# Expert weights in the transposed input's buffer, loaded in five portions during the last attention batches

## The chip, the cores and the metric

One core of a Trainium2 chip runs the whole program in a single launch. The metric is the device time of one execution in microseconds. The engines are TensorE (PE in the profile, its weight loads PEld), VectorE (DVE), ScalarE (ACT), GpSimd (POOL) and SyncE (SP, SPq where it issues DMAs); sixteen DMA engines carry all transfers.

## The reference

An input x of 32 batches, 256 tokens and 128 features is normalised per token. Attention with 16 heads of 8 features, a causal mask and relative positions clipped to 2 gives s. A mixture of experts on the same normalised tokens gives g, and the output is x + s * g:

```python
xn = _layernorm(x, axis=-1)
s = _L0_attn_ref(xn, W_q, b_q, W_k, b_k, W_v, b_v, W_o, b_o, rel_k_table, rel_v_table)
# _L0_ffn_ref, with 8 experts of which each token takes the 2 with the highest gate:
h1 = jax.nn.relu(jnp.einsum('th,ehf->etf', xt, w1) + b1[:, None, :])
out_e = jnp.einsum('etf,efh->eth', h1, w2) + b2[:, None, :]
out = jnp.einsum('eth,te->th', out_e, mask)
g = _silu(out)
x = x + s * g
```

w1 is 8 x 128 x 512 and w2 is 8 x 512 x 128, in float32: 256 KB each per expert.

## The kernel before

The program has three blocks, each with its own instruction streams for the five engines; a block ends when all its engines have reached its end, and only then does the next one begin.

The first block (lines 219 to 486) normalises x, writes the normalised tokens to DRAM (`xn_dram`), turns them into `xnT`, which has the features on the partitions (2 + 64 * 128 = 8,194 columns), and works out which tokens go to which expert and to which of 72 tiles of 256 slots.

The second block, `attention`, runs over the 32 batches, software-pipelined: the body for b (from -3 to 33) does the projections of batch b+3, the stacks of b+2, the maxima of b+1, exponentials and values of b, and the output of b-1 and b-2. It is unrolled in full. ScalarE copies the columns of batch b+4 out of `xnT` at L850 and counts that in `xb_done`; nothing later reads them. SP's stream per body is, in this order: a row of maxima for the second half of batch b (L646), a wait until the slots of batch b-1 have been scattered, `load_stage(b)` (L638, two DMAs), the stack loads q_st and k_st for the first half of batch b+2 (L634), the row of maxima for the first half of batch b+1 (L646), and the stack loads for the second half of b+2. TensorE needs a stack at L1094 (maxima) and the row of maxima at L1114 (exponentials). POOL scatters the normalised tokens of batch b into the experts' slots with four indirect DMAs (L728), and waits for all of them at the block's end (L740). VectorE's last work is the output at L980.

The third block, `experts`, loads all weights into `w_all` (8 x 1,156 columns), each expert's row being w1 (512 columns), w2 (512), b1 (4) and b2 (128). SP issues one DMA for all of w1 (L1301), eight for w2 (L1303) and one for b2 (L1305), 4,608 KB in all, and then the slots of the 72 tiles, eight tiles ahead (L1312). VectorE waits for all weights, adds b1 (L1411) and copies, for each tile, its expert's row to one of four `w_cur` (L1420). TensorE transposes the slots (L1354) and multiplies by w1 (L1364) and w2 (L1376); POOL scatters the results to DRAM (L1340). At the end they are read back (L1324), gated and added (L1444 to L1455), and stored (L1329). An order written out by hand fixes each engine's stream; queues are first in, first out on each engine's instruction stream.

Of the kernel before, what the change touches and what calls it, by code (L numbers as in the profile page):

```python
# [6 lines left out]
F32 = mybir.dt.float32  # L7
# [18 lines left out]
P = 128  # L26
S = 256
E = 128
# [4 lines left out]
FFN = 512  # L33
NEXP = 8
FC = FFN // P
# [13 lines left out]
Q_PARTS = [0, 0, 0, 1, 1, 2]  # L49
K_PARTS = [2, 0, 1, 0, 1, 0]  # L50
LEAD = NEAR - 1
MAXROW = PROD + len(Q_PARTS) * D
ROWS = MAXROW + 3

# [42 lines left out]
def program(nc, x, W_q, b_q, W_k, b_k, W_v, b_v, W_o, b_o, rel_k, rel_v, gate_w, gate_b,  # L97
            w1, b1, w2, b2, c, out):
    NB = x.shape[0]
    NT = NB * TT  # L100
# [4 lines left out]
    x_t = x.rearrange("b (t p) e -> p (b t) e", p=P)  # L105
    out_t = out.rearrange("b (t p) e -> p (b t) e", p=P)

    with ExitStack() as ctx:
        def sb(name, shape, dt=F32):
            return ctx.enter_context(nc.sbuf_tensor(name, shape, dt))  # L110
# [6 lines left out]
        attn_all = sb("attn_all", [P, NT, E])  # L117
        ident = sb("ident", [P, P])
# [7 lines left out]
        tile_expert = sb("tile_expert", [P, NTILE], U32)  # L126
        pad_pos = sb("pad_pos", [P, PADS], U32)
        pad_dest = sb("pad_dest", [P, PADS], U32)
        turned = ctx.enter_context(ExitStack())
        xnT = turned.enter_context(nc.sbuf_tensor("xnT", [P, LEAD + NT * P], F32))  # L130

        def sb_up_to_1(name, shape, dt=F32):
            return turned.enter_context(nc.sbuf_tensor(name, shape, dt))
# [355 lines left out]
        with ExitStack() as c1:  # L489
            attention(nc, c1, NB, RS, xnT, attn_all, wqkv, wo, ident, ident_bf, bo_row,  # L490
                      b_q, b_k, b_v, rel_k, rel_v, c, xn_dram, xd, pos_all, dest_all, pad_pos, pad_dest,
                      (q_st, k_st, near_mask, bias_col, rk_col, bv_col, rv_all, heads, cst_in))


        turned.close()
        with ExitStack() as c2:
            experts(nc, c2, NT, x_t, attn_all, tile_expert, ident, b1_sb, w1, w2, b2, xd, out_t)


def attention(nc, ctx, NB, RS, xnT, attn_all, wqkv, wo, ident, ident_bf, bo_row, b_q, b_k, b_v, rel_k, rel_v, c,  # L500
              xn_dram, xd, pos_all, dest_all, pad_pos, pad_dest, loaded):
    def sb(name, shape, dt=F32):
        return ctx.enter_context(nc.sbuf_tensor(name, shape, dt))

# [121 lines left out]
    with nc.Block() as block:  # L626
        @block.sync
        def _(sp):
            def stack(half, v):
                hs = slice(half * HH, (half + 1) * HH)  # L630
                rows = slice(half * P // 2, (half + 1) * P // 2)
                for w, st in enumerate((q_st[v], k_st[v])):
                    src = parts_dram[v][w, :, rows, :].rearrange("c (d h) q -> c d (h q)", d=D)
                    sp.dma_start(st[PROD:MAXROW, hs, :].rearrange("r h q -> r (h q)"), src).then_inc(stack_in[v][half], 16)  # L634

            def load_stage(n):
                for s in range(TOPK):
                    sp.dma_start(stage[:, s, :, 0:E], xn_dram[:, bass.ds(n * TT, TT), :]).then_inc(staged, 16)  # L638

            def body(at, on):  # L640
                b, u, hb, _ = at(0)

                def rows_of_max(k, half):
                    n, v, hn, _ = at(k)
                    sp.wait_ge(mT_cp, n * 2 + half + 1)
                    sp.dma_start(q_st[v][MAXROW:ROWS, half * HH:(half + 1) * HH, :], max_T[half][:]).then_inc(mrow_in[half], 16)  # L646

                if on[0]:
                    rows_of_max(0, 1)
                    if on[-1]:  # L650
                        sp.wait_ge(scattered, b * 64)
                    load_stage(b)
                if on[2]:
                    n, v, hn, _ = at(2)
                    if on[0]:
                        sp.wait_ge(exp_ps, b * NS + 3)
                    sp.wait_ge(parts_out[v][0], hn * 16 + 16)
                    stack(0, v)
                if on[1]:
                    rows_of_max(1, 0)  # L660
                if on[2]:
                    n, v, hn, _ = at(2)
                    if on[0]:
                        sp.wait_ge(exp_ps, b * NS + 6)
                    sp.wait_ge(parts_out[v][1], hn * 16 + 16)
                    stack(1, v)

            pipeline(sp, body)

        NSTK = 2 * 16  # L670
# [555 lines left out]
            pipeline(pe, body)  # L1226


def experts(nc, ctx, NT, x_t, attn_all, tile_expert, ident, b1_sb, w1, w2, b2, xd, out_t):
    def sb(name, shape, dt=F32):  # L1230
        return ctx.enter_context(nc.sbuf_tensor(name, shape, dt))

    def sem(name):
        return ctx.enter_context(nc.semaphore(name))
# [8 lines left out]
    GT = NT // OUT_G  # L1243
    HELD = OUT_G // 2

    W2, B1, B2 = FFN, FFN + FC * E, FFN + FC * E + FC
    WIDTH = B2 + E
    w_all = sb("w_all", [P, NEXP, WIDTH])
    w_cur = [sb(f"w_cur{i}", [P, WIDTH]) for i in range(4)]
    slots = [sb(f"slots{i}", [P, TS, E + 1]) for i in range(RING)]  # L1250
    y_sb = [sb(f"y_sb{i}", [P, TS, E]) for i in range(RING)]
# [7 lines left out]
    ps_h = [[bank(f"ps_h{i}{j}") for j in range(2)] for i in range(2)]  # L1259
    ps_y = [bank(f"ps_y{i}") for i in range(2)]  # L1260

    w_in = sem("w_in")
    b1_cp = sem("b1_cp")
    x_in = sem("x_again_in")
    slots_in = [sem(f"slots_in{i}") for i in range(RING)]
# [32 lines left out]
    with nc.Block() as block:  # L1298
        @block.sync
        def _(sp):  # L1300
            sp.dma_start(w_all[:, :, 0:W2], w1.rearrange("e p f -> p e f")).then_inc(w_in, 16)  # L1301
            for e in range(NEXP):
                sp.dma_start(w_all[:, e, W2:B1].rearrange("p (c n) -> p c n", n=E),  # L1303
                             w2[e].rearrange("(c p) n -> p c n", p=P)).then_inc(w_in, 16)
            sp.dma_start(w_all[:, :, B2:], b2[None, :, :].to_broadcast([P, NEXP, E])).then_inc(w_in, 16)  # L1305

            def body(at, on):
                if on(2):
                    n, u, q = at(2)
                    if on(2 - RING):  # L1310
                        sp.wait_ge(y_out[u], q * 32)
                    sp.dma_start(slots[u][:], xd.rearrange("(n p) e -> p n e", p=P)[:, bass.ds(n * TS, TS), :]  # L1312
                        ).then_inc(slots_in[u], 16)

            pipeline(sp, body)
            sp.dma_start(x_all[:], x_t).then_inc(x_in, 16)
            for i in range(RING):
                sp.wait_ge(y_out[i], NTILE // RING * 32)
            for g in range(OUT_G):
                ts = slice(g * GT, (g + 1) * GT)  # L1320
                if g >= HELD:
                    sp.wait_ge(summed, g - HELD + 1)
                for s, dst in enumerate((y_first[:, ts, :], y_second[:, g % HELD * GT:(g % HELD + 1) * GT, :])):
                    sp.dma_start(dst, yd[s * N:(s + 1) * N, :].rearrange("(t p) e -> p t e", p=P)[:, ts, :]  # L1324
                                 ).then_inc(y_in[g], 16)
            for g in range(OUT_G):
                ts = slice(g * GT, (g + 1) * GT)
                sp.wait_ge(fin, g + 1)
                sp.dma_start(out_t[:, ts, :], x_all[:, ts, :]).then_inc(out_done, 16)  # L1329
            sp.wait_ge(out_done, 16 * OUT_G)  # L1330
# [76 lines left out]

        @block.vector
        def _(dve):
            dve.wait_ge(w_in, 16 * (2 + NEXP))  # L1410
            nc.vector.tensor_copy(w_all[:, :, B1:B2], b1_sb[:]).then_inc(b1_cp, 1)  # L1411
            dve.wait_ge(b1_cp, 1)

# [68 lines left out]
```

## Time and profile before

| | |
|---|---|
| median of 3 runs | 1031.99 us (1030.05 to 1032.54) |
| the profiled execution | 1033.47 us |
| its span, first to last instruction | 1031.7 us |
| TensorE busy | 879.8 us (85%) |
| VectorE, ScalarE, GpSimd busy | 694.2, 503.1, 549.6 us |
| mean granted TensorE clock | 0.923 |
| moved by DMA | 122.13 MB |

Times of rows count from the first instruction of the profiled execution. A granted clock of 1.00 is TensorE at 2.4 GHz, 0.50 at 1.2 GHz. The DMA share is the mean busy share of the sixteen DMA engines and can come out a little above 1. An arrow in brackets names what ended the idle time ahead of an instruction. Busy shares are means over stages with different limits, so the stages are read one by one.

### The profile page before, as it was taken

How to read it: one execution, taken by the hardware profiler on the slowest of the kernel's cores; microseconds unless marked ns; L12 is line 12 of the kernel's file. 1: busy time of each engine (PE TensorE's matmuls, PEld its weight loads, DVE VectorE, ACT ScalarE, POOL GpSimd, SP SyncE). 2: the span in 40 equal slices, each digit the busy share in tenths (PEclk: the TensorE clock that was granted, in tenths of full speed). 3: DMA queues.
4: the chain of work that ended last, by engine and by line, in shares of the span. 5: the costliest groups of instructions: out<-in, count | busy, mean ns of one | idle time of the engine just before them, and what ended most of it. 6: DMA issues, size and time to landing. Idle time of an engine off the chain costs nothing. (4 is left out here: it accounts for less than half of the span.)

```text
span 1031.7 us, 24038 instructions
## 1 busy us (share of the span) xinstructions
PE 879.8 (85%) x8662; PEld 705.0 (68%) x8662; DVE 694.2 (67%) x1665; ACT 503.1 (49%) x920; POOL 549.6 (53%) x835
## 2 busy tenths in 40 slices
PE   2842689999999999999999999954999999999900
PEld 2841566777777777777777776634999999999900
DVE  6646267888788888888886888722555555555537
ACT  1210447676767676777775776531333333333312
POOL 1401337666666666666765677530555555555510
PEclk9996569999999999999998999976999999999955
DMA  9800325344535453534453444226222222222789
GB/s 224 201 17 0 108 74 143 113 135 122 141 112 141 116 141 115 139 115 141 118 146 102 134 122 139 79 71 181 66 75 69 71 71 71 71 71 69 208 208 293
DMA packets 150557, 122.13 MB, mean 118 GB/s; under 512 B 15612, under 2 KB 131996, under 8 KB 150464
## 3 DMA queue, kind: packets, MB, share of 16 engines
q1 hardware_dynamic: 87488, 73.77, 25.8%
q10 hardware_dynamic: 52480, 25.89, 9.5%
q0 software_dynamic: 10496, 21.23, 6.7%
q8 instruction: 58, 0.95, 0.4%
q14 instruction: 35, 0.29, 0.1%
HBM read 67.55 MB, written 52.50 MB: 116 GB/s over the span
## 5 line engine op out<-in xcount | busy, mean ns | idle before, releaser
L756 ACT ACTIVATE probs<-ps_exp 128x1024 f32<-128x1024 f32 x192 | 196.7, 1024 | 158.4 <-PE ps_exp L1117 117.1
L918 DVE TENSOR_REDUCE far_top<-ps_max 128x4 f32<-128x1024 f32 (+1 forms) x192 | 234.0, 1219 | 52.9 <-PE ps_max L1097 28.9
L1340 POOL DMA_INDIRECT outputs_dram<-y_sb,slots x144 | 155.4, 1079 | 147.8 <-DVE y_sb L1435 122.2
L728 POOL DMA_INDIRECT slots_dram<-stage,stage_pos x128 | 125.9, 984 | 60.7 <-issue 55.5
L1376 PEld LDWEIGHTS ps_y<-w_cur,hT 128*128 128x128 f32 x1152 | 139.8, 192 | 3.7
L1376 PE MATMUL ps_y<-w_cur,hT 128*128 128x128 f32 x1152 | 140.1, 275 | 0.0
L1364 PE MATMUL ps_h<-xT,w_cur 128*128 128x256 f32 x576 | 138.4, 384 | 0.5 <-ACT xT L1391 0.5
L1364 PEld LDWEIGHTS ps_h<-xT,w_cur 128*128 128x128 f32 x576 | 105.3, 193 | 12.4 <-ACT xT L1391 0.8
L1398 ACT ACTIVATE hT<-ps_h,w_cur 128x256 f32<-128x256 f32 x144 | 60.5, 471 | 100.7 <-PE ps_h L1364 98.0
L692 POOL TENSOR_TENSOR pv_near<-near_v,p_near 128x128 f32<-128x128 f32 x192 | 71.1, 404 | 35.2 <-ACT p_near L829 34.8
L1139 PE MATMUL ps_ctx<-probs,v_aug 128*32 128x256 f32 x1024 | 83.2, 397 | 0.0
L1428 DVE TENSOR_SCALAR hT<-ps_h,w_cur 128x256 f32<-128x256 f32 x144 | 63.0, 479 | 26.4 <-PE ps_h L1364 24.8
L1420 DVE COPY w_cur<-w_all 128x1156 f32 x72 | 55.0, 764 | 33.2 <-DVE y_sb L1435 31.8
L1391 ACT ACTIVATE xT<-ps_turn 128x256 f32<-128x256 f32 x72 | 27.6, 384 | 100.9 <-PE ps_turn L1354 100.8
L1435 DVE TENSOR_TENSOR y_sb<-ps_y,w_cur 128x256 f32<-128x256 f32 x72 | 30.6, 424 | 65.1 <-PE ps_y L1376 65.1
L1094 PEld LDWEIGHTS ps_max<-k_st,q_st 113*128 113x128 bf16 x512 | 32.4, 99 | 46.6 <-issue 38.3
L699 POOL TENSOR_TENSOR rem<-qk,parts 128x512 f32<-128x512 f32 x32 | 35.9, 1122 | 52.1 <-ACT parts L775 52.1
L1080 PE MATMUL ps_x<-wqkv,xb 128*128 128x128 f32 x384 | 62.1, 303 | 1.0 <-DVE near_v L910 1.0
L1094 PE MATMUL ps_max<-k_st,q_st 113*128 113x128 bf16 x512 | 51.4, 224 | 7.5 <-DVE far_top L918 3.5
L1080 PEld LDWEIGHTS ps_x<-wqkv,xb 128*128 128x128 f32 x384 | 54.1, 213 | 1.7 <-DVE near_v L910 1.5
L1068 PE MATMUL ps_x<-heads,prod 128*128 128x16 f32 x384 | 51.8, 274 | 2.3 <-ACT qk L765 2.2
L1068 PEld LDWEIGHTS ps_x<-heads,prod 128*128 128x128 f32 x384 | 48.7, 203 | 6.4 <-issue 3.3
(163 smaller groups left out, 1641.6 us busy)
## 6 DMA issues: line engine op xcount, KB each, us to landing
parts_dram<-parts ACTq DMA_DIRECT2D x64, 384.0 KB, 6.7
q_st<-parts_dram SPq DMA_DIRECT2D x64, 192.0 KB
k_st<-parts_dram SPq DMA_DIRECT2D x64, 192.0 KB
slots<-slots_dram SPq DMA_DIRECT2D x72, 129.0 KB, 2.2
stage<-xn_dram SPq DMA_DIRECT2D x64, 128.0 KB, 2.3
xn_dram<-xn_chunk SPq DMA_DIRECT2D x16, 256.0 KB, 3.5
y_first<-outputs_dram SPq DMA_DIRECT2D x8, 512.0 KB, 7.3
y_second<-outputs_dram SPq DMA_DIRECT2D x8, 512.0 KB, 7.3
```

The lines of the kernel that those rows point to most:

```text
L692: last = nc.gpsimd.tensor_tensor(pv_near[:, t, n, :].rearrange(hd, d=D), near_v[w][:, t, n, :].rearrange(hd, d=D), p_near[u][:, t, n, :, N ...
L728: nc.gpsimd.indirect_dma_start(xd, bass.IndirectOffsetOnAxis(ap=stage_pos[:, t, s:s + 1], axis=0), stage[:, s, t, :], None).then_inc(scatt ...
L756: nc.scalar.activation(probs[s][:], ps_exp[:], ACT.Exp, scale=RS).then_inc(exp_done, 1)
L918: nc.vector.tensor_reduce(far_top[:, t, w * g:w * g + w], ps_max[:].rearrange("p (h k) -> p h k", h=w), AX.X, ALU.max).then_inc(max_rd, 1)
L1068: last = nc.tensor.matmul(X0[:, at_col:at_col + H], prod[:, i, t * P:(t + 1) * P], heads[:], start=True, stop=True, skip_group_check=True)
L1080: last = nc.tensor.matmul(X1[:, i * E:(i + 1) * E], xb[v][:, first:first + P], wqkv[:, 2 * E:], start=True, stop=True, skip_group_check=True)
L1094: nc.tensor.matmul(ps_max[:, i * S + P:(i + 1) * S], q[0:MAXROW, 4 * g + i, P:], k[0:MAXROW, 4 * g + i, P:], start=True, stop=True, skip_g ...
L1139: last = nc.tensor.matmul(ps_ctx[row:row + 32, gg * S:(gg + 1) * S], v_aug[w][:, 0, h, :], probs[s][:, i * S:(i + 1) * S], start=(gg % 2 = ...
L1340: nc.gpsimd.indirect_dma_start(yd, bass.IndirectOffsetOnAxis(ap=slots[u][:, t, E:].bitcast(U32), axis=0), y_sb[u][:, t, :], None).then_inc ...
L1364: last = nc.tensor.matmul(ps_h[u % 2][f // 2][:, f % 2 * SLOT_T:(f % 2 + 1) * SLOT_T], w_cur[u % 4][:, f * P:(f + 1) * P], xT[u % 2][:], s ...
L1376: last = nc.tensor.matmul(ps_y[u % 2][:, t * E:(t + 1) * E], hT[u % 2][:, f, t * P:(t + 1) * P], w_cur[u % 4][:, W2 + f * E:W2 + (f + 1) * E],
L1428: last = nc.vector.tensor_scalar(hT[u % 2][:, f, :], ps_h[u % 2][1][:, (f - 2) * SLOT_T:(f - 1) * SLOT_T], w_cur[u % 4][:, B1 + f:B1 + f + ...
```

## The change

`wide`, a buffer of 9,248 columns that lives through all three blocks, takes the place of both `xnT` and `w_all`: the two are views of its first columns. The weights are no longer loaded at the head of `experts` but from SP's stream in `attention`, in five portions: `load_weights(b - 28)` stands behind `load_stage(b)` in the bodies 28 to 32, with expert 0, expert 1, experts 2 and 3, experts 4 and 5, and experts 6 and 7 with b2. Each expert has one DMA for w1 and one for w2. Portion 0 first waits until ScalarE has copied the last batch out of `xnT`. VectorE's wait for the weights stays where it is, with the new count.

```diff
+W2 = FFN
+B1 = W2 + FC * E
+B2 = B1 + FC
+W_TURNS = [(0,), (1,), (2, 3), (4, 5), (6, 7)]
+WIDTH = B2 + E
...
+        wide = sb("wide", [P, max(LEAD + NT * P, NEXP * WIDTH)])
+        xnT = wide[:, 0:LEAD + NT * P]
+        w_all = wide[:, 0:NEXP * WIDTH].rearrange("p (e w) -> p e w", w=WIDTH)
+        w_in = sem("w_in")
         turned = ctx.enter_context(ExitStack())
-        xnT = turned.enter_context(nc.sbuf_tensor("xnT", [P, LEAD + NT * P], F32))
...
+            def load_weights(part):
+                if not 0 <= part < len(W_TURNS):
+                    return
+                if part == 0:
+                    sp.wait_ge(xb_done, NB)
+                for e in W_TURNS[part]:
+                    sp.dma_start(w_all[:, e, 0:W2], w1[e]).then_inc(w_in, 16)
+                    sp.dma_start(w_all[:, e, W2:B1].rearrange("p (c n) -> p c n", n=E),
+                                 w2[e].rearrange("(c p) n -> p c n", p=P)).then_inc(w_in, 16)
+                if part == len(W_TURNS) - 1:
+                    sp.dma_start(w_all[:, :, B2:], b2[None, :, :].to_broadcast([P, NEXP, E])).then_inc(w_in, 16)
...
                     load_stage(b)
+                load_weights(b - (NB - 4))
                 if on[2]:
...
-    w_all = sb("w_all", [P, NEXP, WIDTH])
...
-            sp.dma_start(w_all[:, :, 0:W2], w1.rearrange("e p f -> p e f")).then_inc(w_in, 16)
-            for e in range(NEXP):
-                sp.dma_start(w_all[:, e, W2:B1].rearrange("p (c n) -> p c n", n=E),
-                             w2[e].rearrange("(c p) n -> p c n", p=P)).then_inc(w_in, 16)
-            sp.dma_start(w_all[:, :, B2:], b2[None, :, :].to_broadcast([P, NEXP, E])).then_inc(w_in, 16)
...
-            dve.wait_ge(w_in, 16 * (2 + NEXP))
+            dve.wait_ge(w_in, 16 * (2 * NEXP + 1))
```

## Rows read from the trace of the kernel before

**Rows 1.** Windows by stage: stretch, length, busy us per engine, granted clock, DMA share, GB/s.

```profile
560.00:691.00 131.00, 122.98 (x1486) 86.81 (x1484) 95.62 (x253) 81.59 (x135) 80.62 (x144) 0.96 0.35 101
691.26:709.17 17.91, 0.00 (x0) 0.00 (x0) 0.18 (x1) 0.00 (x0) 0.00 (x0) 0.50 1.03 293
...
714.60:978.00 263.40, 263.40 (x1830) 248.69 (x1829) 145.25 (x282) 86.41 (x212) 150.07 (x139) 1.00 0.28 83
```

**Rows 2.** The chain that ended last, 691 to 710: start, length, what.

```profile
691.32 0.38 SPq L1301
...
691.75 0.58 SPq L1303
...
693.95 3.90 SPq L1303
...
703.51 5.62 DMA slots<-slots_dram
...
709.17 1.18 PE ps_turn L1354 x4
```

**Rows 3.** Timeline of VectorE at both seams: start, length, what, idle before.

```profile
96.87 0.16 DVE L862 TENSOR_TENSOR key_bias<-bias_col,rk_col 128x1 f32<-128x1 f32 x1 [0.32 <-PEq L219]
...
690.62 0.42 DVE L980 TENSOR_TENSOR attn_all<-ps_x,out_bias 128x256 f32<-128x256 f32 x1 [2.48 <-PE ps_x L1190]
708.69 0.18 DVE L1411 COPY w_all<-b_sb 128x32 f32<-128x32 f32 x1 [17.65 <-DMA w_all<-in_L_ffn_b]
709.91 1.52 DVE L1420 COPY w_cur<-w_all 128x1156 f32 x2 [1.04 <-issue]
```

**Rows 4.** Lines L1312 and then L1303: duration ns, and issue to landing, min/median/max.

```profile
L1312 SPq DMA_DIRECT2D slots<-slots_dram x72: 372/373/1710, 703.5 to 959.1; - x72
...
DMA to landing us min/median/max: 2.0/2.2/5.6
...
L1303 SPq DMA_DIRECT2D w_all<-in_L_ffn_w x8: 499/834/3897, 691.8 to 701.7; - x8
...
DMA to landing us min/median/max: 4.9/7.6/9.5
```

**Rows 5.** Windows of shorter stretches, columns as in rows 1.

```profile
629.00:632.00 3.00, 3.00 (x36) 2.01 (x34) 2.72 (x8) 2.19 (x5) 2.06 (x5) 1.00 0.45 120
...
641.00:643.00 2.00, 2.00 (x23) 1.64 (x20) 1.22 (x1) 1.35 (x2) 1.97 (x5) 1.00 0.98 305
...
693.00:709.20 16.20, 0.03 (x1) 0.03 (x1) 0.18 (x1) 0.00 (x0) 0.00 (x0) 0.50 1.11 320
...
715.00:716.00 1.00, 1.00 (x6) 0.83 (x5) 1.00 (x3) 0.72 (x3) 0.00 (x0) 0.79 0.00 0
...
644.00:647.00 3.00, 3.00 (x26) 2.95 (x23) 1.42 (x3) 1.02 (x1) 1.89 (x5) 0.50 0.27 79
```

**Rows 6.** Timeline of SyncE's DMA queue in the last batches: start, length, what.

```profile
629.37 0.77 SPq L634 DMA_DIRECT2D q_st<-parts_dram  x1
...
660.41 0.93 SPq L638 DMA_DIRECT2D stage<-xn_dram  x2
667.86 5.66 SPq L646 DMA_DIRECT2D q_st<-max_T  x2
```

**Rows 7.** Timeline of TensorE, first matmuls that need a stack or maxima.

```profile
637.70 0.38 PE L1094 MATMUL ps_max<-k_st,q_st 113*128 113x128 bf16 x4
...
655.82 0.38 PE L1094 MATMUL ps_max<-k_st,q_st 113*128 113x128 bf16 x4
...
670.11 0.40 PE L1114 MATMUL ps_exp<-q_st,k_st 116*128 116x128 bf16 x4 [0.67 <-DMA q_st<-max_T]
```

**Rows 8.** Timeline of GpSimd: last scatters of batches 28 and 31, and a wait.

```profile
638.51 0.97 POOL L728 DMA_INDIRECT slots_dram<-stage,stage_pos  x1 [0.30 <-issue]
...
645.76 0.32 POOL L720 COPY stage<-dest_all 128x2 uint32<-128x2 uint32 x2 [0.23 <-DMA slots_dram<-stage,stage_pos]
...
681.63 0.97 POOL L728 DMA_INDIRECT slots_dram<-stage,stage_pos  x1 [0.30 <-issue]
```

More of the change, by code:

```diff
@@ L491, in program @@
                       b_q, b_k, b_v, rel_k, rel_v, c, xn_dram, xd, pos_all, dest_all, pad_pos, pad_dest,
-                      (q_st, k_st, near_mask, bias_col, rk_col, bv_col, rv_all, heads, cst_in))
+                      (q_st, k_st, near_mask, bias_col, rk_col, bv_col, rv_all, heads, cst_in), (w1, w2, b2, w_all, w_in))
         turned.close()
         with ExitStack() as c2:
-            experts(nc, c2, NT, x_t, attn_all, tile_expert, ident, b1_sb, w1, w2, b2, xd, out_t)
+            experts(nc, c2, NT, x_t, attn_all, tile_expert, ident, b1_sb, w_all, w_in, xd, out_t)
 def attention(nc, ctx, NB, RS, xnT, attn_all, wqkv, wo, ident, ident_bf, bo_row, b_q, b_k, b_v, rel_k, rel_v, c,
-              xn_dram, xd, pos_all, dest_all, pad_pos, pad_dest, loaded):
+              xn_dram, xd, pos_all, dest_all, pad_pos, pad_dest, loaded, weights):
     def sb(name, shape, dt=F32):
@@ L634, in stack @@
                     sp.dma_start(st[PROD:MAXROW, hs, :].rearrange("r h q -> r (h q)"), src).then_inc(stack_in[v][half], 16)
+            w1, w2, b2, w_all, w_in = weights
+            def load_weights(part):
[9 more added lines that the diff above has]
+                    sp.dma_start(w_all[:, :, B2:], b2[None, :, :].to_broadcast([P, NEXP, E])).then_inc(w_in, 16)
             def load_stage(n):
@@ L1226, in _, with experts @@
             pipeline(pe, body)
-def experts(nc, ctx, NT, x_t, attn_all, tile_expert, ident, b1_sb, w1, w2, b2, xd, out_t):
+def experts(nc, ctx, NT, x_t, attn_all, tile_expert, ident, b1_sb, w_all, w_in, xd, out_t):
     def sb(name, shape, dt=F32):
@@ L1244, in experts @@
     HELD = OUT_G // 2
-    W2, B1, B2 = FFN, FFN + FC * E, FFN + FC * E + FC
-    WIDTH = B2 + E
-    w_all = sb("w_all", [P, NEXP, WIDTH])
     w_cur = [sb(f"w_cur{i}", [P, WIDTH]) for i in range(4)]
@@ L1260, in experts @@
     ps_y = [bank(f"ps_y{i}") for i in range(2)]
-    w_in = sem("w_in")
     b1_cp = sem("b1_cp")
```

## The prediction

> **What bounds the kernel now.** I read the profile in this order: the windows by stage, the chain of work that ended last, the timeline of the stretch where the two blocks meet, and then, for what the change could disturb, the queue of SyncE and the DMA share in the last attention batches. The windows [rows 1] show two stages in which TensorE has next to no idle time (attention to 691, experts from 714.6 to 978), a last stage that moves the outputs, and between the first two a hole: from 691.26 to 709.17 us, 17.91 us, TensorE does nothing and the DMA engines run at a share of 1.03. The chain [rows 2] says what fills the hole: SP issues the weight loads from 691.32, is held up inside them (one issue takes 3.90 us), and only at 703.51 reaches the load of the first tile's slots, which lands 5.62 us later; TensorE starts at 709.17. The reader should see two queues in that: SP's instruction queue (the slot load stands behind ten weight loads) and the DMA queue (it lands late because weights lie ahead of it). VectorE's wait for the weights, at L1411, ends at 708.69 [rows 3], 0.48 us before TensorE's start, so it is second to the slots but hardly so. Only this seam is on the path; what the change is worth is the distance from 709.17 to the new start of TensorE, less what it costs in the last batches.
>
> **The seam.** Ten DMAs leave the head of the experts' block. SP then issues the first slot load at 691.32, where it now issues the first weight load [rows 2]: 703.51 - 691.32 = 12.19 us earlier. A slot load lands 2.2 us after its issue in the median of the 72 (2.0 to 5.6) [rows 4], where the first one now takes 5.62: 3.42 us more. TensorE can start at 691.32 + 2.2 + 0.04 = 693.56 instead of 709.17: 15.61 us earlier. The second tile is transposed right behind the first [rows 2]; its load is issued one slot issue (0.37 us [rows 4]) and a gap later and would land by about 694.0, when the first pair of transposes ends at about 694.1. Bounds for the landing: 2.0 us; and, since eight loads go out at once, 5.6 us, the longest. I take 2.2: the 5.6 stands behind weights, and the steady loads do not; the burst of eight only puts slots behind slots.
>
> What is late next? VectorE. At the earlier seam, that of the first two blocks, its first instruction stood 0.32 us after its last of the block before [rows 3], so a new block starts at once, with no wait for code. Here its last attention instruction ends at 690.62 + 0.42 = 691.04 [rows 3], L1411 would run from about 691.36 to 691.54, and L1420, which followed L1411 by 1.04 us [rows 3], would finish its first copy at 692.58 + 0.76 = 693.34. The first matmul at L1364 comes behind the four transposes (1.18 us [rows 2]) and so not before 694.7: the copy of the weights is 1.4 us early, where it ended, at 710.67, after the transposes. That holds if the weights are in by 693.3.
>
> TensorE's clock does not come back with it. Granted is 0.50 (1.2 GHz) from before the hole until somewhere in 715 to 716 (mean 0.79, so at about 715.4), 6.2 us after TensorE starts again [rows 1, 5], and TensorE's sparse last work in attention does not lift it. I take the same 6.2 us of slow work after the new start, so no gain and no loss. If the clock rose at once, some 5.6 us of busy time at 1.2 GHz would take half: a gain of at most 2.8 us. From 714.6 on, the experts and the output stage have the same instructions and move as a block.
>
> **The five portions.** They come to 2 x 8 + 1 = 17 DMAs (a w1 and a w2 load for each of eight experts, and b2), 4,608 KB as before. Issue: 0.38 us for a w1 load (row of the 2 MB one), 0.58 for the first w2 load [rows 2], 0.83 in the median [rows 4]; with gaps of 0.05, 1.06 us an expert, or 1.3. Transfer: the burst moved 320 GB/s from 693 [rows 5], 293 with its start and end [rows 1]; 512 KB (0.52 MB) take 1.6 to 1.8 us. Each portion is issued behind load_stage of its batch: ahead of 629.37, at about 645.7, at 660.41, and twice at about 673.5, when the last rows of maxima are out (667.86 + 5.66) [rows 6, 8] (in body 32 SP has nothing else, so the last two portions go out together). The wait on xb_done that portion 0 adds is over: the copy of batch 31 is made in body 27. The stage loads themselves stay ahead of the weights.
>
> Expert 0, from 629.3: behind it on SP are the stack loads of batch 30 (q_st at 629.37 [rows 6], k_st 0.8 later), which TensorE needs at L1094 at 637.70 [rows 7]. They go out 1.06 us later and have up to 1.8 us of weights ahead of them. From 629 to 632 the DMA share is only 0.45 [rows 5], so most of the 512 KB fit into idle time of the engines. I estimate that the stack lands some 5 us after its issue now, the shortest landing of a 256 KB weight load being 4.9 [rows 4]: k_st at 635.1, with the portion 636.1 to 637.9, against 637.1 to 637.7, when it must be there for TensorE not to wait: 0 to 0.8 us, I take 0.4. From the far side, such a load took up to 9.5 us in a full queue; k_st issued at 631.2 would land at 640.7 and cost 3.0 to 3.6.
> Expert 1, from 646.8: the stack is needed at 655.82 [rows 7] and goes out by 649.6: nothing, at the far side (9.5 us) 3.3.
> Experts 2 and 3, from 661.3: 2.1 us of issues and 3.6 of transfer end by 667.0. The next entry on SP's queue is the row of maxima for batch 31 at 667.86 [rows 6], for which TensorE already waits 0.67 us at 670.11 [rows 7]. It has 0.9 us to spare: nothing, at the far side (portion issued slowly, last landing 9.5 us after 665) about 4.
> Experts 4 to 7 and b2, from 674.5: nothing of attention follows on SP but the end of the block. Issue takes 4 x 1.06 + 0.83 (the median for b2 too) = 5.1 us (with one hold-up of 3.90, 9.0), transfer of 2,560 KB 8.2 to 9.1 us: all in by about 685, 6 us before the block ends and 8 before VectorE needs them. What they meet is the four scatters of batch 31 on POOL's queue, the last issued at 681.63 [rows 8].
>
> Here the trace and the rule of the Trainium skill, "DMA: Bandwidth & Descriptors", section "Issuing engines are not separate DMA queues", are to be weighed. The rows first: the scatters of batch 28 were issued by 639.48 [rows 8], beside a DMA share of 0.98 from 641 to 643 [rows 5], and POOL, waiting for their landing, went on at 645.76 [rows 8], 6.2 us later; so another queue's traffic does delay them. The rule says that DMAs from different engines run on the same sixteen DMA engines and interleave; by it the weights would push the scatters' landing, on which the block's end waits, and the sum would lose what goes beyond 691. By the rows that is 682.6 + 6.2 = 688.8, or, if every scatter waited for the last weight, 685 + 2.2 = 687.2: both ahead of 691.04. The sum keeps 0.
>
> The buffer that now lives through both stages changes addresses, not instructions: nothing. Nor does traffic slow TensorE: in the two busiest microseconds before the seam, 641 to 643, it is busy throughout at clock 1.00 [rows 5].
>
> **Sum.** -12.19 - 3.42 + 0.4 = -15.2 us. The profiled execution took 1033.47 us (span 1031.70), so 1018.3 for such an execution; it lies 1.48 above the median of the three runs, 1031.99, which gives **1016.8**.
>
> **The rivals.**
> 1. *The late batches lose.* SP's queue puts the stack loads and the row of maxima behind weights. For it: TensorE is busy all but a few per cent there, it already waits for the row of maxima, and the queue held SP for 3.90 us once. Against: each single portion is small and the engines are half idle. Price: at the far sides 3.6 + 3.3 + 4 = 10.9; a likely case is one of these in part, plus a drop of the clock as at 644 to 647, where some 4 us at half speed cost 2 [rows 5]: 1019 to 1024. (The Trainium skill, page "DMA: Bandwidth & Descriptors", section "Queues, rings and completion order", says that descriptors of a ring are taken in order; by that rule this delay is what is to be expected, and it would be the transfer time of what lies ahead.)
> 2. *The slot loads are slow in a burst.* Eight of them go out at once, and the longest landing was 5.6 us [rows 4]. If the first or second lands after 4.2 (an estimate, midway and a little over) to 5.6: 2.0 to 3.4 us back, 1018.8 to 1020.2.
> 3. *The clock comes back earlier.* TensorE rests some 3 us instead of 18.6. Up to 2.8 us more gain, and the drop at 644 may fail to occur (2): 1012 to 1015. Against: the clock had fallen before the hole began.
> 4. *Another wait takes the hole's place*, the landing of the last scatters or weights. It decides from 691.04 (scatters) or 693.3 (weights). With the issue held until 684 and the longest landing, 9.5 us [rows 4], the weights are in at 693.5. It would cost 0 to 3: 1017 to 1020.
> 5. *Slower than before*, by one mechanism: the stack loads of batches 30 and 31 and the row of maxima of 31 land so late that TensorE's busy share falls and the granted clock stays at 0.50 through the tail. Each microsecond of busy work at half speed costs 0.5. Stalls of 10.9 and a slow clock over x us of work cost 10.9 + x/2; from x = 9.4 us on this is above the gain. With the whole stretch from 645 to 684 slow, it is 1016.4 + 10.9 + 19 = about 1046. The trace speaks against it: the drop at 644 (0.50 from 644 to 647) stands beside a mean of 0.96 from 560 to 691 [rows 1, 5].
> 6. *It does not do what it says*: something behind the weights ends the hole anyway. The 17.91 us would stay, 1032. Against: at 96.3 the next block started within 0.33 us [rows 3].
>
> **How the numbers follow.** Forecast (1014.8 to 1018.8) 0.66; rival 1 0.12; rival 2 0.07; rival 3 0.08; rival 4 0.03; rival 5 0.02; rival 6 0.02. The range 1012.5 to 1022 leaves out the upper part of rival 1, rivals 5 and 6 and a tip of rival 3, together 0.13. About 0.3%, 3 us, is what a measurement can tell from no change. Faster by more: all but rivals 5, 6 and a hundredth, 0.95; within: 0.02; slower: 0.03.
>
> **What would show it.** In the changed kernel: no weight load after 691; SP's first slot load within 0.5 us of the end of the block; TensorE's first transpose about 2.3 us after it; L1411 at once; the clock at 0.50 for about 6 us after that; 17 weight loads in four groups behind the stage loads; TensorE's waits for q_st and k_st in 630 to 680 no longer than now. Wrong would be: a block end later than 692 (rivals 1, 4), a first slot landing over 3 us (rival 2), a transpose before 693 or a clock that rises within 3 us (rival 3).

## The result and the profile after

The changed kernel took 1019.93 us in the median of 4 runs (1017.89 to 1025.38), the one before 1031.02 on the same chips: a ratio of 0.9896 with a 95% interval of 0.9863 to 0.9929, 11.1 us less. Two repeats beside other runs of the kernel before gave 1018.18 against 1033.16 (0.9857, 0.9827 to 0.9887) and 1020.90 against 1034.78 (0.9880, 0.9855 to 0.9906), 15.0 and 13.9 less. The forecast was 15.2 less, 1016.8 us, with 1014.8 to 1018.8 as its own band and 1012.5 to 1022 as the range: 1019.93 and 1020.90 lie in the range but above the band, 1018.18 in the band.

The first profiled execution was the longest of its four: 1025.38 us, span 1023.6. Its windows by stage (columns as in rows 1) answer to [rows 1]:

```profile
560.00:698.86 138.86, 129.61 (x1523) 91.78 (x1520) 97.31 (x256) 85.01 (x142) 84.58 (x152) 0.93 0.48 136
698.86:701.94 3.08, 0.00 (x1) 0.01 (x1) 1.69 (x3) 0.00 (x0) 0.00 (x0) 0.50 0.42 99
701.94:706.90 4.96, 4.91 (x14) 3.58 (x15) 0.00 (x0) 0.77 (x2) 0.00 (x0) 0.51 0.60 153
706.90:970.00 263.10, 263.10 (x1831) 248.45 (x1830) 145.43 (x283) 86.31 (x213) 150.20 (x139) 1.00 0.28 83
```

The hole of 17.91 us is down to 3.08. The chain of work (start, length, what) answers to [rows 2]: no weight load is on it at the seam, and its first link there is the first slot load, issued 0.28 us after attention's last instruction and landing after 2.97 us.

```profile
698.92 2.97 DMA slots<-slots_dram
...
701.94 0.70 PE ps_turn L1367 x2
...
703.10 3.78 PE ps_h L1377 x8
```

VectorE's timeline (start, length, what, idle before) answers to [rows 3]. It starts L1424, the old L1411, at once and has its first copy of weights done by 700.94, a microsecond before TensorE's first transpose:

```profile
698.22 0.42 DVE L1003 TENSOR_TENSOR attn_all<-ps_x,out_bias 128x256 f32<-128x256 f32 x1 [2.48 <-PE ps_x L1213]
...
698.96 0.18 DVE L1424 COPY wide<-b_sb 128x32 f32<-128x32 f32 x1 [0.32 <-PEq L634]
...
700.18 1.51 DVE L1433 COPY w_cur<-wide 128x1156 f32 x2 [1.04 <-issue]
```

SyncE's DMA queue answers to [rows 6]. A w1 load is issued in about 0.49 us and a w2 load in 0.43; the last two portions go out as one chain of nine from 682.47, each in 0.43 to 0.51 us, and SP then waits 11.7 us for the block's end (second fence, waits: line, releaser, us, times, longest). The row of maxima of batch 31 starts 7.45 us after its stage load, as in the kernel before, so the portion between the two did not hold SP up:

```profile
634.76 0.88 SPq L660 DMA_DIRECT2D stage<-xn_dram  x2
635.69 0.47 SPq L652 DMA_DIRECT2D wide<-in_L_ffn_w  x1
636.19 0.43 SPq L653 DMA_DIRECT2D wide<-in_L_ffn_w  x1
636.73 0.77 SPq L642 DMA_DIRECT2D q_st<-parts_dram  x1
...
675.72 5.72 SPq L668 DMA_DIRECT2D q_st<-max_T  x2
681.49 0.93 SPq L660 DMA_DIRECT2D stage<-xn_dram  x2
682.47 0.47 SPq L652 DMA_DIRECT2D wide<-in_L_ffn_w  x1
...
686.52 0.51 SPq L656 DMA_DIRECT2D wide<-in_L_ffn_b  x1
698.92 36.20 SPq L1325 DMA_DIRECT2D slots<-slots_dram  x14
```

```profile
SPq L634 <- PEq L634: 11.7, 1, 11.7
```

TensorE's own waits for the DMAs that stand behind weights, from 634 to 700, answer to [rows 7]. The row of maxima is awaited 0.7 us as before; a wait of 0.3 us for k_st is new:

```profile
PE ps_exp L1137 <- DMA q_st<-max_T: 0.7, 1, 0.7
...
PE ps_max L1117 <- DMA k_st<-parts_dram: 0.3, 1, 0.3
```

By these rows the span splits into four pieces, which the table gives for all profiles. "Batch 28" is the start of its stage load on SP's queue, "attention" from there to the end of the last L980 on VectorE, "seam" from there to TensorE's first transpose of slots, "rest" from there to the end of the span.

| profile | span | batch 28 | attention | seam | rest |
|---|---|---|---|---|---|
| before | 1031.7 | 628.4 | 62.66 | 18.13 | 322.53 |
| after | 1023.6 | 634.8 | 63.88 | 3.30 | 321.66 |
| x1_after_again | 1013.9 | 626.7 | 62.77 | 3.64 | 320.77 |
| x2_wide_head | 1039.3 | 634.4 | 63.73 | 18.39 | 322.81 |
| x3_all_last | 1016.3 | 629.6 | 62.63 | 3.14 | 320.98 |
| x4_slots_first | 1031.9 | 626.4 | 63.37 | 2.99 | 339.12 |
| x5_one_expert | 1016.4 | 626.8 | 64.03 | 3.92 | 321.67 |
| x6_twice | 1025.7 | 629.6 | 71.12 | 2.72 | 322.27 |
| x7_slots_spaced | 1020.2 | 631.6 | 63.51 | 3.23 | 321.84 |
| x8_slots_early | 1018.9 | 630.9 | 64.20 | 0.32 | 323.48 |
| x9_after_third | 1018.3 | 629.4 | 63.80 | 3.16 | 321.97 |
| x10_warm | 1017.4 | 631.1 | 62.67 | 4.41 | 319.24 |
| x11_early_warm | 1008.2 | 626.5 | 60.78 | 0.44 | 320.49 |
| x12_slots_early_again | 1015.4 | 627.8 | 63.88 | 0.32 | 323.42 |

Between the first two rows the seam gives 14.83 us and the rest 0.87; attention from batch 28 on takes 1.22 back, and 6.4 were lost before batch 28, in code in which only the buffer had changed. That makes the 8.1 us between the two spans.

The scatter ahead of batch 28 has two parts. From the stage load of batch 2 to that of batch 28 the fourteen profiles take 442.0 to 447.8 us, and the length follows the time that TensorE's clock stood at 0.50 in between: 6.8 us of it in three of the shortest (x4, x5, x11: 442.0 to 442.8), 16 to 17 in the five longest (before, after, x2, x7, x8: 446.8 to 447.8), about half a microsecond for each. What brings these drops on is not known; TensorE is busy for 460 of the 465 us from 160 to 625. The other part lies ahead of batch 2, whose stage load starts between 180.6 and 187.4 us. The 6.4 us between the first two profiles are of this second kind: 180.62 in the one before, where the clock had risen at 142 (and fell for some 3 us at 145), and 187.43 in the first one after, where it stayed at 0.50 until 154.

### The profile page after: what moved, and what is told of

Same layout as the page of the kernel before. It is cut to its first block and busy times, and to the rows that moved or that the text cites. A ratio compares the mean times of both kernels' runs of the same rounds, so it can differ in the third digit from the quotient of the medians.

```text
span 1023.6 us, 24045 instructions
## 1 busy us (share of the span) xinstructions
PE 885.4 (86%) x8662; PEld 708.0 (69%) x8662; DVE 694.4 (68%) x1665; ACT 502.9 (49%) x920; POOL 549.3 (54%) x835
## 5 line engine op out<-in xcount | busy, mean ns | idle before, releaser
L1411 ACT ACTIVATE hT<-ps_h,w_cur 128x256 f32<-128x256 f32 x144 | 60.3, 470 | 99.9 <-PE ps_h L1377 99.9
L1433 DVE COPY w_cur<-wide 128x1156 f32 x72 | 55.0, 764 | 33.2 <-DVE y_sb L1448 31.8
```

## The experiments

**The changed kernel again**, unedited.

> The changed kernel once more, beside the others of this set. In its first profile the seam (end of attention to TensorE's first transpose) took 3.1 us where it had taken 17.9, but batch 28 started 6.4 us later than in the kernel before, in code that is the same. Theory A, the seam gives its 14.8 us and about 0.9 us of clock, and the 6.4 us are chance (where the granted clock drops to 0.50 for some microseconds): median 1016 to 1019, and batch 28 starts in this profile within 3 us of 628. Theory B, the shared buffer slows attention as a whole: batch 28 starts at 633 or later again, median 1019 to 1021. Theory C, the portions cost something from batch 28 on: from batch 28's stage load to the end of attention 64 us or more, where the kernel before took 62.9.

Measured: 1018.18 us, and batch 28 starts at 626.7, 1.7 us earlier than in the kernel before, not 6.4 later. Theory B's strong form, that the buffer costs every execution 5 us or more, falls. Theory C's mark is not met here either, as attention from batch 28 on took 62.77 us; but it took 63.5 to 64.2 in four other profiles with the same portions (x7, x8, x9, x12), and it is the run with seven experts left out, below, that settles C. Over all fourteen profiles batch 28 starts at 626.4 and 628.4 without the shared buffer and anywhere from 626.5 to 634.8 with it.

**The shared buffer alone.**

```diff
-                load_weights(b - (NB - 4))
...
+            for e in range(NEXP):
+                sp.dma_start(w_all[:, e, 0:W2], w1[e]).then_inc(w_in, 16)
+                sp.dma_start(w_all[:, e, W2:B1]..., w2[e]...).then_inc(w_in, 16)
+            sp.dma_start(w_all[:, :, B2:], b2...).then_inc(w_in, 16)
```

> The shared buffer alone: the same 17 weight DMAs, but all at the head of the experts' block, none during attention. Theories A and C (the buffer is free): the seam is back at 17 to 19 us and the time is that of the kernel before, 1030 to 1034. Theory B (the buffer slows attention): 1034 to 1038, with batch 28's start at 633 or later.

Measured: 1035.56 us, ratio to before 1.0028 (1.0001 to 1.0055). The seam is back at 18.39 us, and the whole gain with it: the gain is in the loads' place. But 2.4 us above the kernel before, with an interval that just leaves out 1, is not the clean nothing that theory A wanted, and this profile meets both marks of theory B (1034 to 1038, batch 28 at 633 or later). The seam explains 0.26 of it. By batch 28 the scatter hides an answer: 629.9 in the mean of twelve profiles with the buffer, 627.4 in the two without. Nearer the start it hides less. The stage load of batch 0 starts at 143.94 and 144.00 us in the two profiles without the shared buffer and at 144.33 to 147.16 in all twelve with it, 145.57 in the mean: 1.6 us later. Two profiles are few and no row says why, so a cost of 1 to 2 us ahead of batch 0 is likely, not shown.

**All portions at the end.**

```diff
-W_TURNS = [(0,), (1,), (2, 3), (4, 5), (6, 7)]
+W_TURNS = [(), (), (), (), tuple(range(8))]
```

> All 17 weight DMAs in one portion behind the last stage load, at about 674, none in batches 28 to 30. 4.72 MB at 320 GB/s take 14.7 us, so they are in by about 690, just ahead of the block's end at 691. Theory A (the early portions cost about nothing): same time as the changed kernel within 1 us, or up to 1 us more if the last scatters are pushed back. Theory C (portions in batches 28 to 30 cost 2 to 4 us): 2 to 4 us faster than the changed kernel.

Measured: 1018.87 us, ratio 0.9872 (0.9842 to 0.9903), the same as the changed kernel. Attention took 62.63 us, 0.03 less than in the kernel before, so even 4.7 MB in one burst beside the last batch and its scatters cost attention nothing. But the weights were not in by 690, as expected: the DMA engines are full to 692, attention ends at 692.18, and VectorE waits 1.26 us for b2 (second fence, its timeline). Its first copy is done at 695.43, just after TensorE's transposes begin and about 1 us ahead of the first matmul: this burst just fits.

```profile
688.00:692.00 4.00, 2.30 (x8) 1.21 (x6) 1.06 (x5) 0.38 (x1) 0.00 (x0) 0.50 1.12 340
692.00:694.00 2.00, 0.00 (x0) 0.00 (x0) 0.37 (x2) 0.00 (x0) 0.00 (x0) 0.50 0.35 89
```

```profile
693.45 0.18 DVE L1424 COPY wide<-b_sb 128x32 f32<-128x32 f32 x1 [1.26 <-DMA wide<-in_L_ffn_b]
```

**The slots first, weights as before.**

```diff
+            for n in range(2):
+                sp.dma_start(slots[n][:], xd...[:, n * TS:(n + 1) * TS, :]).then_inc(slots_in[n], 16)
             sp.dma_start(w_all[:, :, 0:W2], w1.rearrange("e p f -> p e f")).then_inc(w_in, 16)
```

> The kernel before, with the loads of the first two tiles' slots issued ahead of the weight loads; nothing else moves. The forecast held that VectorE's wait for the weights ended only 0.5 us before the slots landed, so taking the slot loads off the path alone gives next to nothing: TensorE transposes at about 693.6, but its first matmul at L1364 waits for the weights, 0 to 1 us earlier than before; time 1030 to 1032. The rival, that only SP's order was the matter: 12 to 15 us faster, 1016 to 1019.

Measured: 1034.21 us, ratio 1.0017 (0.9992 to 1.0043). The timelines of TensorE and then of VectorE show the second wait stepping in: the transposes run 2.99 us after attention's end, and the first matmul then waits 16.97 us for the copy of weights, which stands behind the landing of the weights at 708.77.

```profile
692.78 1.15 PE L1359 MATMUL ps_turn<-ident,slots 128*128 128x128 f32 x4 [3.45 <-DMA slots<-slots_dram]
710.90 3.75 PE L1369 MATMUL ps_h<-xT,w_cur 128*128 128x256 f32 x8 [16.97 <-DVE w_cur L1425]
```

```profile
708.77 0.18 DVE L1416 COPY w_all<-b_sb 128x32 f32<-128x32 f32 x1 [18.97 <-DMA w_all<-in_L_ffn_b]
```

So the change pays because it takes both waits away; SP's order alone was worth nothing that can be measured.

**Seven experts' weights left out.**

```diff
-W_TURNS = [(0,), (1,), (2, 3), (4, 5), (6, 7)]
+W_TURNS = [(), (), (), (), (7,)]
...
-            dve.wait_ge(w_in, 16 * (2 * NEXP + 1))
+            dve.wait_ge(w_in, 16 * 3)
```

> Bound from one side: only expert 7's weights and b2 are loaded (1 MB of the 4.6, in the last body); the other seven experts' rows hold what the buffer had before, so the output is not the reference's. No weight DMA in batches 28 to 30. If the portions cost nothing (theory A), batch 28's stage load to the end of attention takes 62.6 to 62.8 us as in the kernel before and in the changed one (62.77 in its second profile), and the median is that of the changed kernel, 1016 to 1020. If contention of the 4.6 MB costs something (theory C), that stretch shrinks by 1 to 4 us.

Seven experts' rows hold what the buffer had before, so the output is not the reference's. Measured: 1020.75 us, ratio 0.9895 (0.9871 to 0.9920), no better than the changed kernel. Attention took 64.03 us without any weight DMA in batches 28 to 30, longer than with them in x1 (62.77) and outside what either theory expected. So the 1.2 us by which attention differed between the first two profiles is not the portions' doing. What divides the profiles into 62.6 to 62.8 and 63.4 to 64.2 is the drop of TensorE's clock near 645: in the first group it is at 0.50 for one stretch of some 3 to 4 us, in the second for one of about 7, as here in the changed kernel's first profile (window, columns as in rows 1):

```profile
648.00:656.00 8.00, 8.00 (x58) 6.41 (x58) 3.54 (x8) 2.39 (x4) 3.96 (x11) 0.57 0.64 185
```

The long one came in five of the eight profiles with the portions of the changed kernel and in three of the five without any in batches 28 to 30 (x2, x4, x5), so the portions do not visibly bring it on.

**The early portions doubled.**

```diff
+                    if part < 3:
+                        sp.dma_start(spare[e, 0], w1[e]).then_inc(spare_in, 16)
+                        sp.dma_start(spare[e, 1]..., w2[e]...).then_inc(spare_in, 16)
                     sp.dma_start(w_all[:, e, 0:W2], w1[e]).then_inc(w_in, 16)
```

> Bound from the other side: in portions 0 to 2 (experts 0 to 3) every weight load is issued twice, once more from DRAM to a spare place in DRAM, ahead of the real one. Queue time ahead of the stack loads of batches 30 and 31 and of the row of maxima of batch 31 is doubled or more. Theory A says that the stack of batch 30 has about 1 us to spare: 1 to 3 us of wait for k_st or q_st there, 0 to 3 for the row of maxima at batch 31 (1 MB more, 3.6 us of transfer against 0.9 to spare); from batch 28 to the end of attention 64 to 69 us. If the DMA engines' idle time swallows this too: 62.8, nothing.

Measured: 1026.83 us, ratio 0.9946 (0.9918 to 0.9974), and attention 71.12 us, 7 to 8 more than in the changed kernel and beyond the range expected. TensorE's waits name the two places, 2.2 us for k_st and 2.5 for the row of maxima:

```profile
PE ps_exp L1145 <- DMA q_st<-max_T: 2.5, 1, 2.5
PE ps_max L1125 <- DMA k_st<-parts_dram: 2.2, 1, 2.2
```

The 4.7 us of waits are not 7 to 8. The windows show the rest: the clock falls at 640.8, as the first of these waits ends, and stays down until 654.5, and falls once more at 678.3, near the end of the second, until 685.3.

```profile
640.00:647.00 7.00, 6.16 (x53) 3.98 (x53) 3.12 (x6) 2.59 (x5) 3.82 (x10) 0.56 0.74 190
647.00:655.00 8.00, 8.00 (x55) 6.35 (x55) 2.83 (x7) 1.91 (x3) 5.81 (x10) 0.53 0.73 196
...
678.00:686.00 8.00, 7.30 (x67) 4.41 (x68) 0.86 (x5) 4.10 (x6) 4.11 (x11) 0.57 0.28 81
```

This is the prediction's rival 5 in small: waits open gaps, the clock falls behind them, and the price is over half as much again as the waits. The changed kernel is one doubling of its first three portions away from it.

**The slot loads spaced.**

```diff
+                    if isinstance(n, int) and n == 2:
+                        sp.wait_ge(slots_in[0], 16)
                     sp.dma_start(slots[u][:], xd...).then_inc(slots_in[u], 16)
```

> In the changed kernel the first slot load landed 2.97 us after its issue, where the sum had taken the 2.2 us of the median. Here the third and later loads wait until the first has landed. If the burst of eight behind it is what slows the first (rival 2 of the prediction): landing 2.2 to 2.4 us. If a first load after a pause, or one whose source was just written, is slow by itself: 2.9 to 3.3 again. The time stays that of the changed kernel within its noise, 1016 to 1020.

Measured: 1021.44 us. The chain gives the first landing as 2.91 us:

```profile
695.41 2.91 DMA slots<-slots_dram
...
698.36 0.70 PE ps_turn L1369 x2
```

With one load behind it instead of seven the first takes as long, so in this profile the burst is not the cause. Over six profiles the first load took 2.97, 3.31, 2.81, 3.59, 2.91 and 2.82 us (after, x1, x3, x5, x7, x9), and 2.40 in x6. Why the first load of the block is slower than the steady 2.2 is open. That it reads what was just scattered is no sufficient reason: in x12, the second run of the next version, two such loads issued 4.5 us ahead of attention's end landed in 2.2 and 2.3 us (in x8 in 2.5 and 2.9).

**Two slot loads ahead of the seam**, run twice.

```diff
+        early = [sb(f"slots_early{i}", [P, SLOT_T // P, E + 1]) for i in range(2)]
...
             pipeline(sp, body)
+            sp.wait_ge(scattered, NB * 64)
+            sp.wait_ge(pad_out, PADS * 16)
+            for n, tile in enumerate(early):
+                sp.dma_start(tile[:], xd...[:, n * TT:(n + 1) * TT, :]).then_inc(early_in[n], 16)
```

> A version meant to go further: the buffers of the first two tiles' slots live through both blocks, and SP issues their loads at the end of its attention stream, once all scatters have landed, which by the rows is 2 to 5 us before the block ends. Then neither slots nor weights are awaited at the seam: TensorE transposes 0.3 to 0.5 us after the end of attention in place of 3.1 to 3.6, and what is late next is VectorE's first copy at L1433's place (about 2.3 us after the end of attention). So the first matmul comes 1.5 to 2.5 us earlier than in the changed kernel, and the median is 1 to 3 us lower, 1014 to 1017. If the scatters land only at the block's end, SP holds the block up and nothing is gained.

> The version with two early slot loads once more, beside the changed kernel on the same chip: 0.5 to 2 us under it in the median, which may be below what the executions' scatter lets one tell; by the trace, from the end of attention to the end of the program 323.5 to 324.2 us against 324.1 to 325.0.

Measured: 1017.42 us, ratio 0.9853 (0.9834 to 0.9873), and 1017.18, ratio 0.9844 (0.9811 to 0.9877), where the changed kernel beside the second had 1020.90. The first missed its 1014 to 1017, and the intervals overlap with that of the changed kernel, so the times alone do not show a gain; the traces do. The timeline of the first: transposes 0.32 us after attention's end, then 1.04 us of wait for VectorE's copy, the first matmul 2.45 us after the end in place of 4.46.

```profile
693.42 1.22 PE L1220 MATMUL ps_x<-wo,o_T 128*128 128x128 f32 x4 [0.47 <-ACT o_T L871]
694.68 0.42 DVE L1010 TENSOR_TENSOR attn_all<-ps_x,out_bias 128x256 f32<-128x256 f32 x1 [2.47 <-PE ps_x L1220]
...
695.42 1.09 PE L1376 MATMUL ps_turn<-ident,slots_early 128*128 128x128 f32 x4 [0.78 <-PEq L636]
...
696.64 1.51 DVE L1442 COPY w_cur<-wide 128x1156 f32 x2 [1.04 <-issue]
697.55 3.75 PE L1386 MATMUL ps_h<-xT,w_cur 128*128 128x256 f32 x8 [1.04 <-DVE w_cur L1442]
```

Two microseconds at the first matmul, but seam and rest together are 323.80 and 323.74, against 324.96, 324.41 and 325.13 in the changed kernel: only 0.6 to 1.4 arrive. The granted clock takes the remainder. It stays at 0.50 until 703.6, 8.5 us after attention's end and 8.2 after the restart; in the three profiles of the changed kernel it rose 7.2 to 8.6 us after attention's end, but only 3.6 to 5.5 after the restart. The whole stretch at 0.50 lasted 13.6 to 13.7 us in all of them:

```profile
695.10:703.00 7.90, 6.54 (x18) 5.06 (x19) 3.24 (x7) 1.88 (x5) 0.00 (x0) 0.50 0.40 101
703.00:704.00 1.00, 1.00 (x5) 0.81 (x4) 0.00 (x0) 0.00 (x0) 0.00 (x0) 0.70 0.00 0
```

**Work without use at the seam**, to ask whether the clock follows TensorE's activity.

```diff
+                    if isinstance(n, int) and n == 0:
+                        for f in range(3):
+                            nc.tensor.matmul(ps_y[1][:], ident[:], attn_all[:, 0:4, :]..., start=True, stop=True)
                     pe.wait_ge(slots_in[u], q * 16 + 16)
```

> The changed kernel, as the mark for the three others of this set: 1016 to 1020, about 15 us (0.985 to 0.99) under the kernel before. Seam 3.0 to 3.9 us, first slot load landing 2.4 to 3.6 us after issue.

> The changed kernel with three matmuls without use (128x512, result never read) at the head of TensorE's experts stream, in the 3 us in which it waits for the first slots. They ask whether TensorE's idleness at the seam is what keeps the granted clock at 0.50 there. In all profiles so far of kernels that preload, the clock fell about 5 us before the end of attention and rose about 5 us after TensorE's restart. If activity from the end of attention on brings the clock back sooner: it rises 3 us earlier against the end of attention, the rest after the first transpose shrinks by 1 to 1.7 us. If it does not: nothing, or up to 0.5 us lost where the third matmul outlasts the wait.

Measured: 1018.42 us, ratio 0.9837 (0.9810 to 0.9865), beside 1020.90 for the changed kernel, with intervals that overlap. The three matmuls take 4.25 us and push the transposes to 4.41 us after attention's end, 1.2 later than in x9; but the clock is back ahead of them, 3.2 us after attention's end, so seam and rest are 323.65, 1.5 less than in x9 and 0.8 less than in x1.

```profile
692.07 1.22 PE L1213 MATMUL ps_x<-wo,o_T 128*128 128x128 f32 x4 [0.47 <-ACT o_T L864]
694.07 4.25 PE L1365 MATMUL ps_y<-attn_all,ident 128*128 128x512 f32 x6 [0.78 <-PEq L634]
698.16 0.60 PE L1371 MATMUL ps_turn<-ident,slots 128*128 128x128 f32 x4
699.01 1.99 PE L1381 MATMUL ps_h<-xT,w_cur 128*128 128x256 f32 x8 [0.25 <-ACT xT L1408]
```

```profile
686.00:697.00 11.00, 7.56 (x20) 4.47 (x21) 3.83 (x12) 0.77 (x2) 0.00 (x0) 0.53 0.33 89
697.00:702.00 5.00, 4.75 (x22) 3.38 (x22) 0.95 (x3) 1.61 (x5) 0.00 (x0) 1.00 0.56 150
```

**Both, with filler in the last attention bodies too.**

```diff
+                def filler(k):
+                    for _ in range(k):
+                        nc.tensor.matmul(ps_max[:, 0:P], ident[:], wo[:], start=True, stop=True, ...)
...
                     if s == 3 and on[-2]:
+                        if not on[0]:
+                            filler(2)
                         out_turn()
+                        if not on[0]:
+                            filler(1)
```

> The version with the first two slot loads ahead of the seam, and idle moments of TensorE in the last two attention bodies and ahead of the first experts' matmul filled with matmuls without use. In that version's profile the first matmul came 2.45 us after the end of attention in place of 4.46, but the clock was at 0.50 until 8 us after the restart, so only part of it reached the end. If the filler brings the clock back sooner, the stretch from the end of attention to the end of the program, 324 to 325 us in the changed kernel and 323.8 in that version, falls to 321 to 322.5; if not, 323.5 to 324.5.

This is the version with the two early slot loads, filler in the last two attention bodies, and two matmuls without use ahead of the experts' first (L1390 below); which filler does what is not separated. Measured: 1012.36 us (1010.01 to 1016.62), ratio 0.9801 (0.9772 to 0.9829), 22.4 us under the kernel before and 8.5 under the changed kernel beside it, clear of it by both intervals. In its profile the clock does not fall at all at the end of attention. The windows from 681 to 695 stand at 1.00, the last output projection takes 0.71 us in place of 1.22, and the experts' first eight matmuls 1.97 in place of 3.78:

```profile
681.00:687.27 6.27, 4.09 (x27) 3.00 (x25) 2.39 (x10) 0.77 (x2) 0.00 (x0) 1.00 0.51 144
687.27:695.00 7.73, 6.65 (x39) 5.79 (x40) 4.12 (x9) 2.61 (x7) 0.00 (x0) 1.00 0.40 104
```

```profile
686.10 0.71 PE L1224 MATMUL ps_x<-wo,o_T 128*128 128x128 f32 x4 [0.25 <-ACT o_T L871]
687.71 0.63 PE L1384 MATMUL ps_turn<-ident,slots_early 128*128 128x128 f32 x4 [0.90 <-PEq L636]
688.18 1.03 PE L1390 MATMUL ps_y<-attn_all,ident 128*128 128x256 f32 x4
689.85 1.97 PE L1398 MATMUL ps_h<-xT,w_cur 128*128 128x256 f32 x8 [0.64 <-DVE w_cur L1454]
```

Against the profile of x9 it is 10.1 us shorter: 4.2 in seam and rest (320.93), 3.0 in attention from batch 28 on (60.78), and 2.9 ahead of batch 28, which no edit accounts for. Of the 3.0, about 1 is the longer slow stretch near 645 that x9 had, since against x1, which had the short one too, attention gains 2.0. So 5.5 to 6.2 us are the version's own, by x1 or by x9. Beside the version without filler (x12, 1017.18) it is 4.8 us.

## Why the prediction was right, and where its terms were off

The seam: right but for its second term. -15.6 us were forecast for TensorE's start, and 14.83, 14.49 and 14.97 came. The first term, 12.19 us of SP's queue, came whole: the slot load is issued at the block's first moment. The step that missed is the second, the landing: 2.2 us were taken from the median of the 72 loads, and the first takes 2.8 to 3.6. The term of 3.42 is 2.3 to 2.8 in the changed kernel. Rival 2 pointed at this load, but only one of the three profiles (3.31) passes the 3 us that it named as its sign, none its 4.2, and its cause, the burst, is not the one, as x7 shows.

What is late next: right. VectorE starts at once and its copy ends ahead of the first matmul. That the two waits were level was confirmed by x4, and x8 shows VectorE as the next to be late, by 1.04 us.

The clock: "no gain and no loss" missed by a microsecond. The piece after the first transpose shrank by 0.87, 1.76 and 0.56 us, since the clock rose 3.6 to 5.5 us after the restart, not 6.2. It is rival 3 in small. That it made good for the slower landing is luck: the forecast had two misses of about the same size and opposite sign.

The five portions: 0.4 us were taken for the stack of batch 30; the first profile shows 0.3 of wait at k_st, its two repeats none, nor do the five other profiles with the same portions; the other portions cost nothing, as the sum had it. (One of its transfer times, 9.1 us for 2,560 KB, is 8.9 by its own 293 GB/s, which changes nothing.) The doubled portions bound this from the other side: the spare time is about what the sum said, and behind it the price is steep. The last scatters of batch 31 had room: in x8, x11 and x12, where SP waits for them, they had landed 4.3, 4.2 and 3.7 us after the end of their last issue, not 6.2, and 2.7 us or more ahead of attention's end. The Trainium skill, "DMA: Bandwidth & Descriptors", section "Issuing engines are not separate DMA queues", says that DMAs of different engines interleave on the same sixteen; it did not turn into a cost here: in x3 the last scatters ran beside a full burst, and attention ended no later.

The buffer: "addresses, not instructions: nothing" is the term most likely to be wrong. x2 leaves 0 to 0.55% for it and for the seam's 0.26 us, and the stage load of batch 0 is 1.6 us later with it in the mean. The step has no reason in the prediction but that the instructions stay the same.

The sum by its traced terms is -14.8 for the seam, -1.1 for the clock and 0 to +0.3 for the portions, 15.6 to 15.9 us; the three comparisons gave 11.1, 15.0 and 13.9, 13.3 in the mean. The 2 to 3 us that are missing are about what x2 and the start of batch 0 suggest for the buffer, but a start of batch 28 that moves by 8 us over three profiles of the same kernel (634.8, 626.7, 629.4) is also enough to move a median of four to six by that. The runs do not separate the two. About half of that scatter goes with the time at 0.50 between batches 2 and 28; what moves the part ahead of batch 2 is open: the clock there differs too (in x1 it was up from 100 on), but x4, where it was slow until 153, has batch 28 earliest of all.

## What to carry to other kernels

A hole between two stages can have two waits of the same length on top of each other; find the second before moving the first, since taking one away can be worth nothing (x4). In these runs loads fitted into an earlier stage at no cost as long as the DMA engines had idle time and each portion was out of the queue before the next transfer on which the bound engine waited; compute that distance for each portion, because beyond it a wait cost more than itself (x6). After such a hole is closed, look at TensorE's granted clock on both sides of it: keeping the array busy through the thin end of the stage before was worth about 5 us, a third of the change itself (x11 against x12; their intervals overlap just, 0.9829 against 0.9811; seam and rest of the traces are 320.93 against 323.74).

## What was not expected of the hardware

- The first slot load of the block landed after 2.4 to 3.6 us, with seven loads behind it or with one, the steady ones after 2.2.
- TensorE's clock near the seam followed activity before the hole as much as after it: restarted 3 us earlier it rose no sooner against the end of attention (x8), with filler in the hole it rose 3.2 us after the end of attention in place of 6.7 to 8.6 (x10), and with filler ahead of it too, it never fell (x11; x10 and x11 by one profile each).
- Batch 28 of one and the same kernel started 626.7, 629.4 and 634.8 us into the execution. Between batches 2 and 28 each microsecond at 0.50 cost about half a microsecond, and such drops came with TensorE 99% busy.
